# Sixteen-head attentions of a ten-layer kernel: the second pass's causal mask as affine selects of the exponentials on GpSimd instead of mask matrix products, with a new order of the instruction streams

### Which function is being tuned?

```python
HEADS = 16   # 8 channels a head
def attention(x, wq, wk, wv, wo, bo):
    b, t, _ = x.shape
    q = (x @ wq).reshape(b, t, HEADS, HEAD_DIM)
    ...
    scores = jnp.einsum('bqhd,bkhd->bhqk', q, k)
    mask = jnp.arange(t)[:, None] < jnp.arange(t)[None, :]
    scores = jnp.where(mask, -jnp.inf, scores)
    attn = jax.nn.softmax(scores / np.sqrt(HEAD_DIM), axis=-1)
    ctx = jnp.einsum('bhqk,bkhd->bqhd', attn, v).reshape(b, t, EMB)
    return ctx @ wo + bo
h = layernorm(x, ln1_scale, ln1_shift)
x = x + attention(h, wq, wk, wv, wo, bo)
```

### Which lines change?

The two identity-by-triangle products at the end of each `turned_scores` are gone, and the score products end the accumulation themselves. The exponential is taken of the unmasked scores. GpSimd then runs, in each step, one affine select per head over the two diagonal blocks (128 by 256 values), in place, which keeps an entry where query is not before key and writes zero elsewhere; `pv` waits for this select (`f_kept`) and no more for the exponential (`f_p`). The buffers of the exponentials are three instead of two. The mask tile `low_bf` becomes a copy of the 0/1 mask and a tile `f_zero` is set to zero; neither is read in the stage. GpSimd's small operations (inverse deviations, bias) are placed between the selects. The order of calls on TensorE, ScalarE and VectorE is rewritten, with `pv` further behind its `turned_scores`, and the loops begin at k = -3 instead of -4. The first-pass mask products stay. Declarations are left out of the diff.

```diff
--- before.py
+++ after.py
@@ -318,6 +320,7 @@
             def _(pool):
                 nc.gpsimd.memset(minus_half[:], -0.5)
                 nc.gpsimd.memset(XP[:], 0.0)
+                nc.gpsimd.memset(f_zero[:], 0.0)
                 nc.gpsimd.memset(consts[:, 7:8], ROOT_BIAS)
                 nc.gpsimd.memset(log_half[:], float(np.log(0.5)))
 
@@ -326,7 +329,7 @@
                 dve.wait_ge(loaded[0], 16)
                 nc.vector.tensor_copy(ident_bf[:], ident)
                 nc.vector.tensor_scalar(up_bf[:], w("mask_up"), NEG, None, ALU.mult)
-                nc.vector.tensor_scalar(low_bf[:], w("mask_low"), NEG, None, ALU.mult)
+                nc.vector.tensor_copy(low_bf[:], w("mask_low"))
                 nc.vector.tensor_scalar(far_bf[:], w("mask_up"), FAR, None, ALU.mult)
                 nc.vector.tensor_scalar(minus_far_bf[:], w("mask_up"), -0.5 * FAR, None, ALU.mult)
 
@@ -375,7 +378,7 @@
         R_MORE = R_BUF[11:] + [HT[:], XB[:].rearrange("p t d -> p (t d)")] + [R_FIVE[:, i, :] for i in range(5)]
 
         f_QA, f_KA, f_QB = (ROWS[:, i] for i in range(3))
-        f_PT = [scr(i * 2 * CAUSAL, 2, CAUSAL) for i in range(2)]
+        f_PT = [scr(i * 2 * CAUSAL, 2, CAUSAL) for i in (0, 1, 20)]
         MN = scr(4 * CAUSAL, NT, G, P)
 
 
@@ -1119,10 +1122,8 @@
                             for hh in range(2):
                                 h = 2 * j + hh
                                 g, r = h // J, slice(32 * (h % J), 32 * (h % J) + 32)
-                                mm(bank(4 + hh, i * SEQ, SEQ + i * P), keys[k % 3][r, g, i * P:i * P + P],
-                                   queries[k % 3][r, g, i * P:SEQ], start=(i == 0), stop=False, skip_group_check=True)
-                        for hh in range(2):
-                            last = mm(diagonals(4 + hh), ident_bf[:], both_tiles(low_bf), start=False, stop=True, skip_group_check=True)
+                                last = mm(bank(4 + hh, i * SEQ, SEQ + i * P), keys[k % 3][r, g, i * P:i * P + P],
+                                          queries[k % 3][r, g, i * P:SEQ], start=(i == 0), stop=True, skip_group_check=True)
                         last.then_inc(f_st, 1)
 
                     def pv(k, j):
@@ -1130,13 +1131,13 @@
                         if not exists(k):
                             return
                         n = steps * k + j
-                        pe.wait_ge(f_p, n + 1)
+                        pe.wait_ge(f_kept, n + 1)
                         if j == 0:
                             pe.wait_ge(f_v, k + 1)
                             pe.wait_ge(f_rows, 1)
                             if k:
                                 pe.wait_ge(f_ctx, 2 * k)
-                        weigh_values(j, k % 2, 6, f_V, f_ones, [f_PT[n % 2][:, hh, :] for hh in range(2)]).then_inc(f_pv, 1)
+                        weigh_values(j, k % 2, 6, f_V, f_ones, [f_PT[n % 3][:, hh, :] for hh in range(2)]).then_inc(f_pv, 1)
 
                     def output(k):
 
@@ -1148,40 +1149,40 @@
                             last = mm(bank(7, t * D, t * D + D), half(k, CTX)[:, t * P:t * P + P], w("f_wo"), start=True, stop=True)
                         last.then_inc(f_y, 1)
 
-                    for k in range(-4, count + 2):
+                    for k in range(-3, count + 2):
+                        turn_maxima(k - 1, 1)
+                        pv(k - 2, 7)
+                        values(k)
+                        scores(k, 1)
+                        turned_scores(k - 1, 1)
+                        turn_normed(k + 1)
                         scores(k, 2)
-                        turned_scores(k - 1, 0)
-                        turn_maxima(k - 1, 1)
-                        turned_scores(k - 1, 1)
+                        project(k + 1, 0)
+                        turned_scores(k - 1, 2)
+                        scores(k, 3)
                         pv(k - 1, 0)
-                        values(k)
-                        turned_scores(k - 1, 2)
-                        project(k + 1, 0)
+                        project(k + 1, 1)
+                        turned_scores(k - 1, 3)
                         pv(k - 1, 1)
-                        scores(k, 3)
-                        turned_scores(k - 1, 3)
-                        project(k + 1, 1)
                         scores(k, 4)
-                        scores(k, 5)
-                        pv(k - 1, 2)
                         turned_scores(k - 1, 4)
                         project(k + 1, 2)
+                        scores(k, 5)
                         scores(k, 6)
-                        pv(k - 1, 3)
+                        pv(k - 1, 2)
+                        project(k + 1, 3)
                         turned_scores(k - 1, 5)
                         scores(k, 7)
-                        project(k + 1, 3)
+                        pv(k - 1, 3)
+                        turned_scores(k - 1, 6)
+                        output(k - 2)
                         pv(k - 1, 4)
                         scores(k + 1, 0)
-                        turned_scores(k - 1, 6)
-                        scores(k + 1, 1)
-                        pv(k - 1, 5)
-                        output(k - 2)
                         turned_scores(k - 1, 7)
                         turn_maxima(k, 0)
+                        pv(k - 1, 5)
                         pv(k - 1, 6)
-                        pv(k - 1, 7)
-                        turn_normed(k + 2)
+                        turned_scores(k, 0)
 
                 @block.scalar
                 def _(act):
@@ -1217,9 +1218,9 @@
                             return
                         n = steps * k + j
                         act.wait_ge(f_st, n + 1)
-                        if n >= 2:
-                            act.wait_ge(f_pv, n - 1)
-                        A(f_PT[n % 2], PS[:, 4:6, 0:CAUSAL], ACT.Exp, scale=SCALE_F).then_inc(f_p, 1)
+                        if n >= 3:
+                            act.wait_ge(f_pv, n - 2)
+                        A(f_PT[n % 3], PS[:, 4:6, 0:CAUSAL], ACT.Exp, scale=SCALE_F).then_inc(f_p, 1)
 
                     def denominators(k):
 
@@ -1235,21 +1236,21 @@
                         act.wait_ge(f_logden, 2 * k + 2)
                         A(den, den, ACT.Exp, scale=-1.0).then_inc(f_den_ready, 1)
 
-                    for k in range(-4, count + 2):
+                    for k in range(-3, count + 2):
+                        denominators(k - 2)
+                        take_normed(k + 1)
+                        weights(k - 1, 1)
+                        high(k + 1, 0)
                         weights(k - 1, 2)
-                        high(k + 1, 0)
                         high(k + 1, 1)
                         weights(k - 1, 3)
                         weights(k - 1, 4)
                         high(k + 1, 2)
+                        high(k + 1, 3)
                         weights(k - 1, 5)
-                        high(k + 1, 3)
                         weights(k - 1, 6)
                         weights(k - 1, 7)
-                        denominators(k - 1)
-                        take_normed(k + 2)
                         weights(k, 0)
-                        weights(k, 1)
 
                 @block.vector
                 def _(dve):
@@ -1364,29 +1365,29 @@
                         Y = YALL[:, 2 * k:2 * k + 2, :]
                         TT(Y, bank(7, 0, SEQ).rearrange("p (t d) -> p t d", t=2), Y, ALU.add).then_inc(x_out, 1)
 
-                    for k in range(-4, count + 2):
+                    for k in range(-3, count + 2):
+                        inner_normed(k + 1)
+                        take_values(k)
+                        outer_normed(k + 2)
+                        maxima(k, 1)
+                        normalise(k - 2)
+                        split(k + 1, 0)
+                        maxima(k, 2)
+                        split(k + 1, 1)
                         maxima(k, 3)
-                        split(k + 1, 1)
                         maxima(k, 4)
+                        split(k + 1, 2)
                         maxima(k, 5)
-                        outer_normed(k + 3)
-                        split(k + 1, 2)
                         maxima(k, 6)
+                        split(k + 1, 3)
                         maxima(k, 7)
-                        inner_moments(k + 3)
+                        add_output(k - 2)
                         negate(k)
-                        split(k + 1, 3)
+                        inner_moments(k + 2)
+                        outer_moments(k + 3)
+                        add_maxima(k, 0)
                         maxima(k + 1, 0)
-                        add_output(k - 2)
-                        add_maxima(k, 0)
-                        inner_normed(k + 3)
-                        outer_moments(k + 4)
-                        normalise(k - 1)
-                        maxima(k + 1, 1)
                         add_maxima(k, 1)
-                        take_values(k + 1)
```

(31 more changed lines are left out.)

### What did one profiled run look like?

How to read it: one execution, slowest core, us unless ns; L and a number is a source line. 1 busy time by engine, 2 the same in 40 slices (tenths; PEclk the granted TensorE clock), 3 DMA queues, 4 the chain that set the end, 5 groups by cost and what they waited for, 6 DMA issues and landing times. The chain is left out here.

```text
span 2161.1 us, 32508 instructions
## 1 busy us (share of the span) xinstructions
PE 1822.0 (84%) x12000; PEld 1283.9 (59%) x12000; DVE 1454.7 (67%) x3033; ACT 1035.1 (48%) x1587; POOL 387.3 (18%) x303
## 2 busy tenths in 40 slices
PE   5799985899976773899979978787788759997999
PEld 4688864788853442565568844343444435664888
DVE  4465554456548996566456659999999956663665
ACT  3344433434423221244444459989898823443443
POOL 1222220222224452000023210000000020000332
PEclk9899997899977896699989977769676557999999
DMA  4000000000010000000000000000000000000000
GB/s 180 1 1 1 1 1 0 1 1 1 1 59 0 1 0 0 1 2 2 2 1 1 1 1 1 1 1 1 1 1 1 1 1 1 2 2 1 6 6 11
DMA packets 5098, 15.98 MB, mean 7 GB/s; under 512 B 208, under 2 KB 4304, under 8 KB 4432
## 3 DMA queue, kind: packets, MB, share of 16 engines
q1 hardware_dynamic: 4944, 13.91, 1.7%
HBM read 12.86 MB, written 1.05 MB: 6 GB/s over the span
## 5 line engine op out<-in xcount | busy, mean ns | idle before, releaser
L933 DVE TENSOR_TENSOR SCR<-SCR,PS 128x512 f32<-128x512 f32 x320 | 219.3, 686 | 307.6 <-ACT SCR L863 301.4
L863 ACT ACTIVATE SCR<-PS 128x512 f32<-128x512 f32 x320 | 190.6, 596 | 426.2 <-PE PS L795 416.0
L806 PEld LDWEIGHTS PS<-W,SCR 128*128 128x128 f32 (+1 forms) x2560 | 335.2, 192 | 28.0
L806 PE MATMUL PS<-W,SCR 128*128 128x128 f32 (+1 forms) x2560 | 336.7, 275 | 0.0
L793 PE MATMUL PS<-ROWS 128*128 128x512 f32 (+1 forms) x640 | 281.3, 439 | 6.3 <-DVE SCR L933 6.2
L1006 POOL TENSOR_TENSOR ROWS<-W,ROWS 128x704 fp32r<-128x704 f32 (+1 forms) x128 | 194.3, 1518 | 502.2 <-ACT ROWS L834 502.2
L476 POOL TENSOR_TENSOR rstd<-var,minus_half 128x2 f32<-128x2 f32 x96 | 65.8, 703 | 1099.3 <-DVE var L459 1098.9
L795 PE MATMUL PS<-ROWS 128*128 128x512 f32 (+1 forms) x640 | 255.3, 399 | 0.0
L794 PE MATMUL PS<-ROWS 128*128 128x512 f32 (+1 forms) x640 | 255.0, 398 | 0.0
L488 PE MATMUL PS<-SCR 128*32 128x256 f32 (+1 forms) x3072 | 189.1, 375 | 5.2 <-DVE YALL L1816 4.9
L1222 ACT ACTIVATE SCR<-PS 128x768 f32<-128x768 f32 x128 | 103.7, 810 | 147.7 <-PE PS L1125 146.6
(11 more groups left out here) (263 smaller groups left out, 3170.6 us busy)
## 6 DMA issues: line engine op xcount, KB each, us to landing
W<-in_w SPq DMA_DIRECT2D x1, 4418.0 KB, 15.9
W<-in_w SPq DMA_DIRECT2D x1, 3072.0 KB, 10.4
W<-in_w SPq DMA_DIRECT2D x1, 2106.0 KB, 19.7
W<-in_w SPq DMA_DIRECT2D x1, 1484.0 KB, 22.8
XALL<-in_x SPq DMA_DIRECT2D x4, 256.0 KB, 5.5
out<-XALL SPq DMA_DIRECT2D x4, 256.0 KB, 2.3
W<-in_w SPq DMA_DIRECT2D x1, 456.0 KB, 3.7
```

What stands on the lines that cost most here:

```text
L806: last = mm(bank(5 + ge % 2, t * D, t * D + D), m_hid[0:m, g % 3, t * P:t * P + P], w(pre + "_down", u * D, D, rows=m), start=(g % nch == ...
L863: A(m_sg[0:m, g % 3, :], PS[0:m, 1 + g % 2, :], ACT.Silu).then_inc(m_silu, 1)
L933: TT(m_hid[0:m, g % 3, :], m_sg[0:m, g % 3, :], PS[0:m, 3 + g % 2, :], ALU.mult).then_inc(m_h, 1)
```

### How fast was the old version?

| What | Value |
|---|---|
| timed runs, median | 2160.18 us |
| profiled execution, own time | 2163.03 us |
| its span in the profile | 2161.1 us |
| PE busy | 1822.0 us (84%) |
| DVE busy | 1454.7 us (67%) |
| ACT busy | 1035.1 us (48%) |
| POOL busy | 387.3 us (18%) |
| second-pass mask product, L1125 | 256 matmuls, 282 ns median |
| exponential of the second pass, L1222 | 128 of 810 ns |
| maxima, L1322 | 256 reductions, 128.6 us in all |

### What was predicted before the run?

The prediction took TensorE to bound the changed stage, busy 19.65 of 20 us. Mask products, an old wait and new waits summed to 2160 - 42 - 9 + 13 = 2122 us; it predicted 2123 us, range 2108 to 2146 us.

### Faster or slower?

The kernel now needs 1.3% less time.

The changed kernel takes 2132.22 us (median of four runs, 2130.04 to 2133.86) against 2160.05 us before: the ratio is 0.9869 with a 95% interval of 0.9856 to 0.9882, so it is 1.3% or 28 us faster. Its profiled execution took 2133.86 us, with a span of 2132.1 us.

What follows compares the result with a forecast made beforehand.

Steps and rivals of the forecast that it cites:

- The main cause: In the changed stage, second-pass mask products come off TensorE, the bound engine: 128 x 0.33 = 42 us saved.
- cover the select's delay: New order puts two or more other groups of products ahead of each weighing of the values; a third buffer helps.
- The cost of a select: On GpSimd, 0.7 to 1.0 us each, 1.4 to 2.0 us a step, against a step of 2.74 us.
- The slower case: GpSimd becomes the bound if a select costs over 1.6 us; at 1.75 us, 2215 us; chance of slower 0.08.
- The gain per sequence: In the stage, 24.5 us a sequence falls by mask pairs and an old wait, less new waits: 24.5 - 2.4 = 22.1 us.
- 0.33 us for each of 8 mask pairs: On TensorE, time from the start of a second-pass mask pair to the next product, saved in each step.
- 0.56 us for a wait that would go: TensorE's once-a-sequence wait for the exponential may go in the new order, at most 16 x 0.56 = 9 us.
- 0.8 us for waits that would come: Tighter turns of shared bank 7 and of VectorE give back 0.8 us a sequence, 13 us in all.
- The load of VectorE: In the stage, VectorE's busy time rises from 13.58 to about 15.2 of 20 us, giving some waits back.
- the count: Mask saving taken for 8 steps a sequence, 8 sequences and two executions of the stage: 128 x 0.33 = 42 us.
- the likeliest case: Whole kernel at 2123 us; chance of faster by over 0.3% is 0.88.

### Why was the prediction right on the outcome and too generous on the size?

**The main cause is as forecast.** TensorE bounds the stage, and its second-pass mask products were pure load on it. With them put back into the new order, in place of the selects, the kernel took 2162.3 us, against 2132.2 us without: 30.1 us, more than the whole gain of 28. At full rate a sequence took 24.15 us with them and 22.14 us without. The new order by itself gave nothing (2162.3 against 2160.4 us before, ratio 1.001), though it saved 0.4 us a sequence at full rate.

**The swap and the order need each other.** Medians in us:

| second-pass mask | old order | new order |
|---|---|---|
| mask products on TensorE | 2160.4 | 2162.3 |
| selects on GpSimd | 2154.9 | 2132.2 |
| left out | 2134.9 | 2129.9 |

In the old order the selects cost 2154.9 - 2134.9 = 20 us over having no mask, in the new one 2.3 us, which is not clear of noise. The prediction said that the new order would cover the select's delay, and it does: TensorE waited for it 0.6 us in all, against 7.3 us with the selects in the old order. It did not say that without the new order most of the gain would be lost. At full rate the swap saved 1.2 us a sequence in the old order, half of the 2.4 us with both. The selects themselves cost 0.4 us a sequence there, and more in the ends of the two stages: with them the ends took 41.7 and 43.6 us, without any mask 36.5 us each. In the first case the granted clock was 0.50 through much of the last sequence and a step took 2.05 us, in the second it was 1.00 and the step took 1.43 us. That the selects bring the clock down was not tested by itself; the timed runs with them in the old order spread from 2145 to 2166 us.

**The cost of a select was put too high, with no effect.** It was estimated at 0.7 to 1.0 us from a tiny operation (695 ns) and a two-input one of 128x512 (1264 ns); it takes 406 ns. The Trainium skill, "GPSIMD Engine Reference", section 4.1, says that one-input elementwise work on GpSimd runs at about VectorE's rate and two-input work at about half. The trace agrees: the one-input select of 256 columns takes 406 ns where VectorE's reduction over 256 takes 417 ns, and a two-input operation of 128x512 takes 1268 ns on GpSimd and 686 ns on VectorE. A tiny operation was the wrong neighbour to reason from, and so was a two-input one. The slower case, GpSimd as the bound with over 1.6 us a select, was far off: the two selects of a step take 0.77 us together.

**The gain per sequence came out right by luck, from three misses that cancel.** The prediction took 0.33 us for each of 8 mask pairs, 0.56 us for a wait that would go and 0.8 us for waits that would come: 24.5 - 2.4 = 22.1 us. Measured is 22.14 us. But the pairs average 0.29 us, 2.3 us a sequence: where a projection or transpose followed, the next product started 0.23 us after the mask pair's start, not 0.33. The wait of 0.56 us was read in the end of the stage; at full rate it is 0.35 us a sequence, as in this row of PE before:

```profile
976.84 0.45 PE L1122 MATMUL PS<-ROWS 32*128 32x256 f32 x4 [0.36 <-ACT SCR L1222]
```

And the new waits are 0.25 us a sequence, 0.20 us of it for bank 7, not 0.8. The load of VectorE did rise as forecast, from 13.0 to 15.0 of 20 us over the four sequences, but TensorE waited for it no longer than these 0.25 us. So the sum reads -2.30 - 0.35 + 0.25 = -2.40 us. The two halves measured by themselves are 2.0 us for the products and 0.4 us for the order.

**The step that failed is the count: the saving at full rate was taken for all 16 sequences.** That gives 38 us; the timed medians give 28. Of the 10 us that are missing, under 4 lie in the changed stages. They saved 18.0 and 16.6 us, where eight sequences at 2.4 us would be 19.2 each. Only four sequences in each stage run at full rate, 9.6 us a stage. The fill, up to the first output product, saved 6.6 and 6.2 us, the end 1.8 and 0.8 us. These two must not be read as they stand, because in the new order the first output product comes about 3.0 us of work earlier, which has moved from the fill to the end. On equal work the fill saves about 3.6 and 3.2 us and the end about 4.8 and 3.8 us (estimates). They hold 15 and 17 of the 64 second-pass steps of a stage, for which the full-rate saving of 0.30 us a step would give 4.5 and 5.1 us.

In the end TensorE is not the bound: second-pass scores and the exponential take turns on one pair of PSUM banks, and a step was 1.43 us where TensorE had 1.16 us of work. With the exponential of the last sequence cut to half its columns the step fell to exactly 1.16 us. Even so the mask pair paid there, since it stood between the scores and the exponential: the step had been 1.76 us. Two things took back some of it. In one turn a stage ScalarE takes the denominators of the sequence before ahead of the exponential; that turn took 2.21 us in both kernels, and the products gone from it only lengthened TensorE's wait from 1.00 to 1.77 us. And in the second stage the granted clock fell in the last sequence (0.79 on average over 4 us), and that end was 1.0 us longer than the first.

The rest of the miss lies outside the changed stages, and the prediction had no term for it. The code there is the same, but the profile after is 5.6 us longer there than that before. The granted clock goes the same way (0.89 against 0.90 ahead of the first stage, 0.94 against 0.95 behind the second). The kernel with the shorter exponentials, with the same code outside the stages, was no longer there than the kernel before, so this looks like scatter between executions; its cause is left open.

The time, 2132 us, lies inside the range of 2108 to 2146 us, 9 us above the likeliest case.

### What carries over to other kernels?

A mask that is added by matrix products can leave a TensorE-bound stage and become a one-input select on an idle engine, but the move puts a new link between the exponential and its consumer. In this kernel it paid in full only with the stream reordered so that the consumer stands some products behind, with a buffer more: check who waits for the new operation, before counting the products removed. Count a saving per sequence only for the sequences that run at full rate, and read a wait that is to be counted once a sequence from one of those. Price fill and end from their own rows, and cut two kernels at a marker with the same work ahead of it in both. Price a short product by its mean slot over a whole period, not by one instance.

### What did the runs show of the hardware that was not expected?

The clock of TensorE can fall in the middle of a stage where TensorE had only short waits. With the selects in the old order, the windows show this in the first stage (the columns: length; busy time and count of PE, PEld, DVE, ACT, POOL; granted clock; DMA share; GB/s):

```profile
1012.00:1020.00 8.00, 7.41 (x92) 4.35 (x88) 3.71 (x10) 3.82 (x7) 1.53 (x4) 1.00 0.00 0
1020.00:1028.00 8.00, 7.56 (x54) 4.58 (x52) 3.98 (x10) 2.50 (x5) 2.29 (x6) 0.58 0.01 2
1028.00:1036.00 8.00, 8.00 (x80) 4.78 (x79) 5.19 (x12) 3.31 (x7) 1.53 (x4) 0.99 0.00 1
```

The granted clock averages 0.58 from 1020 to 1028 us, mostly its lower level of 1.2 GHz, after a window with 7.41 us of work in 8. The four products of a projection took 2.07 us there instead of 1.13, and this sequence 26.14 us instead of 23.34: the fall cost 2.8 us. The three sequences before it had the same short waits and no fall. Such falls come in some places and not in others, which fits the wide spread of this kernel's runs, 2145 to 2166 us. The end of the second stage of the changed kernel shows the same after the wait of 1.77 us:

```profile
1937.00:1941.00 4.00, 4.00 (x64) 2.55 (x63) 1.51 (x4) 1.60 (x3) 1.53 (x4) 1.00 0.01 4
1941.00:1945.00 4.00, 2.23 (x26) 1.41 (x24) 0.84 (x2) 2.40 (x5) 1.53 (x4) 0.79 0.00 0
```

The Trainium skill, "TensorE: Matmul & The Clock Gate", section "What's actually happening", holds that the lower clock is the default state and that activity releases it. The fills agree: TensorE had idled for 8 us when the first stage after began, and the clock stayed at 0.50 until about 909 us, 49 us into the stage. TensorE worked 17.74 us of the 20 from 880 to 900 us, and all 4 us from 904 to 908 us, just before the clock rose. In the first stage of the same kernel the same wait of 1.77 us cost no clock, so whether a short wait costs one can't be read from its length alone.
